# The middle batches of a transformer layer: a loop with registers in each engine's program, or straight code

### What is the reference?

```python
mod = silu(c) @ wmod                        # six vectors per batch: sa, ca, ga, sb, cb, gb
h = layernorm(x) * (1 + ca) + sa            # x: 8 batches x 512 rows x 128
x = x + ga * attention(h)                   # 16 heads of 8, softmax(q k + q rel[q - k]), plus a gated
                                            # linear-attention term num / den, then Wo
h = layernorm(x) * (1 + cb) + sb
x = x + gb * (routed_experts(h) + shared(h))  # 32 experts of 64 units, top 4 of 8 groups, top 8 experts
```

### What does the change do?

In each of the five programs the hardware loop `Fori(1, B - 1)` becomes a Python loop, `range(1, B - 1)`, so that the six passes are written out one after the other. The batch number in them is then a constant, and so is every value that a wait compares with and every address that depends on the batch.

```diff
@@ sync
-            with sp.Fori(1, B - 1) as t:
+            for t in range(1, B - 1):
                 one_batch(t)
                 store_out(t - 1)
@@ gpsimd
-            with pool.Fori(1, B - 1) as t:
+            for t in range(1, B - 1):
                 one_batch(t, True)
@@ scalar
-            with act.Fori(1, B - 1) as t:
+            for t in range(1, B - 1):
                 attend(t, True)
                 after_attend(t, True, True)
@@ vector
-            with dve.Fori(1, B - 1) as t:
+            for t in range(1, B - 1):
                 keep(t - 1)
                 prepare(t + 1)
                 after_attend(t, True, True)
@@ tensor
-            with pe.Fori(1, B - 1) as t:
+            for t in range(1, B - 1):
                 attend(t, True, t - 1)
                 after_attend(t, True, True)
```

### Where does the old version spend its time?

How to read it: one execution, slowest core, us unless ns; L and a number is a source line. 1 busy time by engine, 2 the same in 40 slices (tenths; PEclk the granted TensorE clock), 3 DMA queues, 4 the chain that set the end, 5 groups by cost and what they waited for, 6 DMA issues and landing times. The chain is left out here.

```text
span 1387.8 us, 36495 instructions
## 1 busy us (share of the span) xinstructions
PE 1185.0 (85%) x14724; PEld 675.6 (49%) x14724; DVE 742.3 (53%) x1320; ACT 560.0 (40%) x916; POOL 352.8 (25%) x236
## 2 busy tenths in 40 slices
PE   2187976898889889898899988898898988998898
PEld 1124731673357533674347633575336733575454
DVE  7894568337834377245853378343862467402422
ACT  1103620653246432563336532464325622364443
POOL 5800500222224022151223222240220512200433
PEclk9999985899989999999999999999998999999999
DMA  5320221122002210022101220022100221000000
GB/s 161 91 74 25 68 72 51 27 65 80 30 19 67 46 70 9 20 67 67 56 2 34 71 77 26 19 67 48 67 10 19 68 78 45 10 3 9 1 9 8
DMA packets 51561, 63.61 MB, mean 46 GB/s; under 512 B 17200, under 2 KB 46768, under 8 KB 47152
## 3 DMA queue, kind: packets, MB, share of 16 engines
q1 hardware_dynamic: 51392, 61.16, 14.7%
HBM read 42.14 MB, written 19.01 MB: 44 GB/s over the span
## 5 line engine op out<-in xcount | busy, mean ns | idle before, releaser
L543 ACT ACTIVATE probs<-ps 128x512 f32<-128x512 f32 x512 | 294.1, 598 | 240.2 <-PE ps L1070 211.7
L779 DVE TENSOR_REDUCE col_max<-ps 128x2 bf16<-128x1024 f32 x256 | 308.8, 1227 | 119.4 <-PE ps L1042 117.8
L459 POOL TENSOR_TENSOR probs<-probs,spread 128x512 f32<-128x512 f32 x128 | 164.1, 1282 | 645.8 <-DVE probs L794 531.5
L1070 PE MATMUL ps<-qrel,rel 128*128 128x32 bf16 x5120 | 210.5, 194 | 0.0
L1070 PEld LDWEIGHTS ps<-qrel,rel 128*128 128x128 bf16 x5120 | 181.6, 102 | 0.0
L559 ACT ACTIVATE probs<-ps 128x512 f32<-128x512 f32 x136 | 81.3, 598 | 211.4 <-PE ps L1120 211.3
L1063 PE MATMUL ps<-qst,kst 128*128 128x64 bf16 x2560 | 137.0, 200 | 33.9 <-issue 17.7
L1086 PE MATMUL ps<-probs,v_ones 128*32 128x256 f32 x2048 | 158.6, 390 | 2.5 <-ACT probs L543 1.5
L1033 PE MATMUL ps<-k_pc,content_op 64*128 64x512 bf16 x512 | 115.7, 445 | 49.6 <-DVE col_max L779 46.5
L1063 PEld LDWEIGHTS ps<-qst,kst 128*128 128x128 bf16 x2560 | 104.3, 102 | 94.2 <-issue 78.1
L1153 PE MATMUL ps<-probs,wd 128*128 128x512 f32 x272 | 148.9, 639 | 0.0
(11 more groups left out here) (166 smaller groups left out, 1329.3 us busy)
## 6 DMA issues: line engine op xcount, KB each, us to landing
qst<-q_pieces SPq DMA_DIRECT2D x96, 64.0 KB
qrel<-q_pieces SPq DMA_DIRECT2D x32, 192.0 KB
qrel<-q_pieces SPq DMA_DIRECT2D x32, 128.0 KB
q_pieces<-q_pc SPq DMA_DIRECT2D x8, 384.0 KB, 3.0
k_pieces<-k_pc SPq DMA_DIRECT2D x8, 384.0 KB, 2.5
q_pieces<-q_even SPq DMA_DIRECT2D x8, 384.0 KB, 3.6
q_pieces<-q_odd SPq DMA_DIRECT2D x8, 384.0 KB, 4.2
k_pieces<-far_pc SPq DMA_DIRECT2D x8, 384.0 KB, 4.9
```

The source lines that it names most:

```text
L459: pool.tensor_tensor(inner[:, n % NINNER, :], gated[:, n % NGATED, :], spread[:, n % NSPREAD, :], ALU.mult).then_inc(inner_done, 1)
L543: act.activation(probs[:, u % 2, :, q0:q0 + QG], bank[n % NT].rearrange("p (h q) -> p h q", q=QG), ACT.Exp, scale=SCORE_SCALE).then_inc(ex ...
L779: dve.tensor_reduce(col_max[:, :, u], ps[:, pair:pair + 2, :], AX_X, ALU.max).then_inc(group_maxima, 1)
L1070: last = pe.matmul(by_query[:, :, j:j + 2], rel[:, t0:t0 + P], qrel[:, :, q0:q0 + 2], start=False, stop=(j == QG - 2), skip_group_check=True)
```

### What were the times without the change?

| | before |
|---|---|
| median of 3 runs | 1387.42 us (1384.71 to 1393.13) |
| the profiled execution: own time, span | 1389.6 us, 1387.8 us |
| mean granted TensorE clock | 0.946 of full speed |
| PE, TensorE matmul, busy | 1185.0 us (85%), 14724 instructions |
| DVE, VectorE, busy | 742.3 us (53%) |
| ACT, ScalarE, busy | 560.0 us (40%) |
| POOL, GpSimd, busy | 352.8 us (25%) |
| instructions in all | 36495 |
| instruction queues (q8 and q14) | 2.13 MB and 0.32 MB |

### What did the forecast say?

The prediction took TensorE, busy 85% of the span, to bound the kernel where the change acts. From 1387.4 us it took 26 us for five edges and 1 us for registers, giving 1360 us; it predicted 1360.5 us, range 1352 to 1370.

### Faster or slower?

The edit saved 2.3% of the run time.

| | before | after |
|---|---|---|
| median of 6 runs | 1389.11 us (1382.26 to 1393.13) | 1355.22 us (1352.3 to 1356.9) |
| span of the profiled execution | 1387.8 us | 1355.1 us |
| mean granted TensorE clock | 0.946 | 0.96 |
| PE busy | 1185.0 us | 1178.5 us |
| instructions in all | 36495 | 34038 |

The ratio is 0.977, with an interval from 0.9746 to 0.9795: 33.9 us less.

What follows compares the result with a forecast made beforehand.

Steps and rivals of the forecast that it cites:

- TensorE's jumps back: At the five jumps from one pass to the next, TensorE's first scores matmul idles about 3.5 us each; straight code removes this.
- The size of an edge: From last transpose to first matmul with far keys: 11.62 us looped, 6.40 us straight; 5.2 us each, 26 us for five.
- the six waits that it counted for the jumps: TensorE's first scores matmul of a batch waited six times for nothing the profile shows: 17.7 us in all, 3.6 us at most.
- The straight edge at the exit: Where batch 7 follows the last pass without a jump: 6.40 us, with ScalarE's late table load already in it.
- The low clock behind the gap: After the idle stretch at a jump, TensorE's granted clock is 0.50 (1.2 GHz) over the next 8 us.
- Register handling at 1 us: Register arithmetic in front of waits: operations last 37 ns, matmuls beside them run back to back; removing them gains 1 us.
- More loading of code as the way to a slower kernel: Straight program stalls at fetches inside batches, once or twice per batch at 3.5 us plus low clock: about 1391 us.

### Why was the prediction right, and where its sum was short?

The prediction was 1360.5 us with a range from 1352 to 1370 us; measured were 1355.2 us.

**TensorE's jumps back are the main cause: right.** At each of the five places where one batch followed another over the jump (the edges, from a batch's last transpose to the next batch's first matmul with far keys), the prediction took 3.5 us of idle time and the low clock behind it as the cost. They account for 25.2 of the 32.7 us between the two profiled executions. With TensorE's six passes alone written out and the other four engines still looping, the kernel took 1354.15 us against 1389.93 us, which is all of the change's gain. Left alone in its loop, with the others straight, TensorE held the kernel at 1380.02 us.

**The size of an edge: right.** The prediction read 5.2 us off one edge, laid beside the one at the loop's exit: 26 us in all. The traces show 57.2 us before and 32.0 us after for five edges: 25.2 us, 5.0 us each. Of the six waits that it counted for the jumps, five belong to them (3.16 to 3.61 us, 17.2 us in all); the sixth, of 0.43 us, falls inside an attention stage. The straight edge at the exit was a good measure because it already held what straight code costs, ScalarE's late table load (0.74 us for each edge).

**What the 3.5 us are: most likely the fetch of the code at the jump's target.** With a prefetch hint for the jump in the loop, and jump and registers kept, the idle time fell from 3.47 to 0.31 us and the kernel from 1389.93 to 1366.93 us. TensorE's taken branch lasts 3.34 to 3.79 us in the trace of the kernel before and 0.35 to 0.39 us with the hint, and each of the five gaps holds one instruction transfer of 16,384 bytes. The Trainium skill, "Runtime: NRT & Kernel Launch", section "Instruction fetch mechanics", says that a taken branch to code outside the small window already loaded forces a DMA fetch before the engine can go on; these numbers agree with it. "Advanced Engine Details and Errata" in the Trainium skill, section "Control Flow Timing", gives about 108 ns for a compare-and-branch. The trace has 83 ns for TensorE's branch when it isn't taken and 45 to 63 ns for the taken ones of the other engines, both below it; TensorE's taken ones stand far above it.

**The low clock behind the gap: right.** The prediction counted the stretch at 0.50 (1.2 GHz) after each gap as part of the edge. A pause of 3.7 us put at the five edges of the straight kernel, without any jump, brought a clock of 0.50 over the next 4 us and cost 26.9 us of time for 18.5 us of idle time. So the clock falls behind such an idle time without any jump. How long it stays low varies: about 4 us behind a pause, 8 us behind the first jump. A pause of 3.7 us cost 4.3 us at its edge and 1.0 us in the stage after attention; a jump with 3.4 us of idle time cost 5.0 us at its edge.

**Register handling at 1 us: the term that was mis-sized.** The prediction saw that register operations last 37 ns and that TensorE's matmuls run back to back beside them, and gave all of them 1 us. It looked at TensorE. Between the jumps, in the stage after attention, VectorE sets the pace for some 33 us of each batch. With VectorE's passes alone written out this stretch fell from 33.2 to 32.6 us in a pass, 3.4 us in six passes, and the kernel from 1388.11 to 1383.07 us. In the changed kernel, where the other engines are straight too, the stretch is 32.5 us, about 0.7 us less per pass, so the loops cost about 4.2 us there and not 1. VectorE's 672 register operations of 40 ns sum to 27 us in the trace of the kernel before; most of them are hidden.

**A low clock in the middle of one batch: not in the prediction.** All stages after attention together are 6.9 us shorter in the changed kernel. Besides the 4.2 us, 2.9 us lie in one batch: in the kernel before, this stretch took 36.1 us in batch 2 and 33.2 us in the five others, with TensorE's clock at 0.51 from 494 to 500 us:

```profile
494.00:500.00 6.00, 6.00 (x22) 0.51 0.19 79
```

The changed kernel has 32.4 to 32.5 us in all six. With TensorE alone straight and with VectorE alone straight, batch 2 has such a stretch too (36.0 and 35.5 us), with TensorE alone looped batch 4 (35.6 us); the straight kernel with pauses has none. Whether the loops bring this low clock or it merely fell there in these executions is not shown. That the placing of the clock alone can move these stages is: the pauses, which touch none of their instructions, made the six of them 6.2 us longer.

**More loading of code as the way to a slower kernel: it did not happen.** The prediction's 1391 us for it were one stall of 5.2 us in each of six batches; two would have been 1422 us. The instruction queues carried 2.17 MB after and 2.45 MB before, and no gap on issue appeared inside the straight batches.

**Why the halves don't add.** TensorE's passes written out alone bring 35.8 us and the other four engines' 9.9 us, 45.7 us together, but the whole change 33.9 us. In the profiled executions the halves count 7.3 us too much at the edges and 3.3 us in the stages after attention. ScalarE's late table load is 3.7 us of the 7.3 us, since it is hidden while TensorE has its gap at the edge. The other 3.6 us are shorter edges with TensorE looped and the rest straight, where the clock came back sooner (7.1 us instead of 8.2 us from the first scores to the first far keys after batch 1). What moves the low stretches of the clock was not isolated.

### What carries over to other kernels?

Look for "issue" waits at the first instruction of a loop's body on the engine that bounds the kernel: with a body of thousands of instructions each jump back cost 3.4 us of idle time plus 1.6 us for the low clock behind it. Write the passes out on that engine first; alone it gave as much here as all five (1354.15 and 1355.22 us), because ScalarE's loop kept its table load off the path while VectorE's loop still cost its part. TensorE and VectorE straight with ScalarE looped was not run; taking VectorE's 3.4 us off 1354.15 us gives an estimate of 1351 us. For a program that must stay a loop a hint for the jump gave 23.0 of 33.9 us, at the price of a gap of 2 us where the loop ends. Where the pace passes from one engine to another inside a batch, look at the loop overhead of that engine too, not only of the busiest one.

### What was not expected of the hardware?

- TensorE's taken jump lasted 3.3 to 3.8 us, while the taken jumps of the other four engines, with far fewer instructions in a pass, lasted 45 to 63 ns.
- The straight programs moved fewer bytes through the instruction queues than the loops did (2.17 against 2.45 MB), though their code is longer. The loops executed 2,457 instructions more.
- In straight code ScalarE's table load for the exponential came behind its wait for the first scores (403.19 us), in the loop ahead of it (402.05 us with TensorE alone written out). That cost 0.74 us per edge as soon as TensorE no longer had a gap there.
- A hint for a jump moves a cost as well as removing one: 1.97 us of idle time appeared after the last pass, where the jump was not taken.
- VectorE's loop had a gap on issue of 0.21 us in the middle of its top-k search in each of six passes; it went with straight code.
